# One quarter of four of the down projection split beside and behind the scans, products a scan ahead, last expert in two halves

**Profiler page.** How to read it: one execution, slowest core, us unless ns; L and a number is a source line. 1 busy time by engine, 2 the same in 40 slices (tenths; PEclk the granted TensorE clock), 3 DMA queues, 4 the chain that set the end, 5 groups by cost and what they waited for, 6 DMA issues and landing times.

```text
span 496.3 us, 6148 instructions
## 1 busy us (share of the span) xinstructions
PE 482.4 (97%) x1833; PEld 296.0 (60%) x1833; DVE 353.3 (71%) x685; ACT 317.8 (64%) x540; POOL 230.2 (46%) x252
## 2 busy tenths in 40 slices
PE   8997999999999999999999989999999999999996
PEld 4675775565546546545744745555566555777774
DVE  3889877759964875995486899934759994567644
ACT  3775786676646667564656765545786555787773
POOL 3234532627865162785416168724625873431322
PEclk9999999999999999999999999999999999999999
DMA  8761120058310017640003554111026621002200
GB/s 257 255 232 44 42 64 23 23 158 224 128 42 1 1 44 209 176 126 1 1 3 127 148 166 149 48 65 42 0 92 182 195 65 42 1 0 115 79 1 21
DMA packets 21296, 44.57 MB, mean 90 GB/s; under 512 B 3856, under 2 KB 4240, under 8 KB 21264
## 3 DMA queue, kind: packets, MB, share of 16 engines
q1 hardware_dynamic: 14928, 32.66, 20.7%
q10 hardware_dynamic: 6336, 11.54, 7.8%
HBM read 40.91 MB, written 3.28 MB: 89 GB/s over the span
## 4 chain that ended last, share of the span: by engine, by line
PE 83%; DVE 7%; issue 5%; ACT 3%; POOL 2%; POOLq 0%; ACTq 0%; DVEq 0%
PE Y L354 24%; PE U L331 11%; PE U L335 10%; PE U L334 10%; PE Y L349 4%; PE Y L350 4%; PE Y L351 4%; PE A L423 3%; PE A L415 2%; PE A L409 1%; PE Y L358 1%; DVE hid_lo L742 1%; PE A L382 1%; ACT xnt L521 1%; PE A L442 1%
## 5 line engine op out<-in xcount | busy, mean ns | idle before, releaser
L549 ACT ACTIVATE hid<-U,small 128x512 f32<-128x512 f32 x161 | 110.4, 689 | 95.5 <-PE U L335 95.1
L354 PE MATMUL Y<-hid,w 128*128 128x512 f32 x322 | 164.2, 591 | 0.0
L331 PE MATMUL U<-xhi,w1lo 128*128 128x512 f32 x256 | 160.4, 626 | 1.1 <-ACT hid_hi L547 0.6
L890 POOL TENSOR_TENSOR xT<-xT,gy 128x512 f32<-128x512 f32 x63 | 82.2, 1304 | 157.8 <-DVE gy L751 157.6
L334 PE MATMUL U<-xlo,w1hi 128*128 128x512 f32 x256 | 100.6, 393 | 0.2 <-DVE xlo L683 0.2
L335 PE MATMUL U<-xhi,w1hi 128*128 128x512 f32 x256 | 100.8, 394 | 0.0
L742 DVE TENSOR_TENSOR hid_lo<-hid,hid_hi 128x512 fp32r<-128x512 f32 x95 | 76.1, 809 | 34.6 <-ACT hid_hi L547 34.2
L546 ACT ACTIVATE hid<-U,small 128x512 f32<-128x512 f32 x95 | 65.5, 689 | 40.1 <-PE U L335 36.5
L331 PEld LDWEIGHTS U<-xhi,w1lo 128*128 128x128 f32 x256 | 48.2, 188 | 62.4 <-issue 52.2
L916 POOL TENSOR_TENSOR qs<-q,pool_a 128x512 f32<-128x512 f32 x64 | 76.0, 1187 | 17.4 <-DVE pool_a L791 17.2
L334 PEld LDWEIGHTS U<-xlo,w1hi 128*128 128x128 f32 x256 | 48.4, 189 | 35.5 <-issue 32.4
(11 more groups left out here) (126 smaller groups left out, 511.5 us busy)
## 6 DMA issues: line engine op xcount, KB each, us to landing
G<-gate_dram SPq DMA_DIRECT2D x32, 512.0 KB, 4.3
vb<-v_dram ACTq DMA_DIRECT2D x44, 256.0 KB, 3.4
vb<-v_dram SPq DMA_DIRECT2D x20, 256.0 KB, 4.4
pool_a<-wexp_dram SPq DMA_DIRECT2D x8, 256.0 KB, 6.7
w<-wexp_dram SPq DMA_DIRECT2D x8, 256.0 KB, 6.7
v_dram<-v SPq DMA_DIRECT2D x8, 256.0 KB, 2.2
xnt<-xtok_dram SPq DMA_DIRECT2D x4, 256.0 KB, 4.8
xT<-xT_dram SPq DMA_DIRECT2D x4, 256.0 KB, 7.3
```

Source lines behind the costliest of these rows:

```text
L331: mm(dst, w1lo[:, e, f, :], xhi[:, k % NB, :], start=True, stop=False)
L354: mm(dst, w2[:, g % E, f, :], hid[:, n % HS, :], start=first, stop=final).then_inc(down, 1)
L549: act.activation(hid[:, n % HS, :], U[n % 2][:, :], ACT.Relu, bias=bias).then_inc(h_f, 1)
L890: pool.tensor_tensor(xT[:, h, b, :], xT[:, h, b, :], gy[:, g % 2, :], ALU.add).then_inc(acc, 1)
```

**Timings so far.**

| | before |
|---|---|
| median of 3 runs | 498.45 us |
| the profiled execution's own time | 498.35 us |
| its span in the profile | 496.3 us |
| TensorE busy | 482.4 us (97%) |
| VectorE busy | 353.3 us (71%) |
| ScalarE busy | 317.8 us (64%) |
| GpSimd busy | 230.2 us (46%) |
| TensorE's granted clock, mean | 0.999 |
| chain that ended last, by engine | PE 83%, DVE 7%, issue 5%, ACT 3%, POOL 2% |

**Computes.**

```python
x = x + 0.5 * moe(layernorm(x))
x = x + attn(layernorm(x))
x = x + 0.5 * moe(layernorm(x))

def moe(x):                       # 8 experts, all computed, 2 kept by gates; C = 128, F = 512
    probs = softmax(x @ router_w.T)
    top_w, top_idx = top_k(probs, 2)
    top_w = top_w / (sum(top_w) + 1e-9)
    h = relu(einsum('tc,efc->tef', x, w1) + b1)
    y = einsum('tef,ecf->tec', h, w2) + b2
    return sum over the two of y[top_idx] * top_w

def attn(x):                      # 4 heads, 16 keys and 32 values each
    delta = shifted(x) - x
    z = tanh((x + delta * mu_x) @ W_x1.T)        # low-rank, 5 x 32
    r, w, k, v, g = projections of x + delta * (z @ W_x2 + x_bias)
    for each token t:
        kv = k_t (outer) v_t
        o_t = q_t @ (S + u * kv)
        S = exp(-exp(w_t)) * S + kv
    return (groupnorm(o) * silu(g)) @ W_o.T
```

**Patch.** Of the quarters that fall beside a unit's scans and its tail, the first of every four (of each expert) is now split too, except in the two slots of `LATE`; the other slots keep three of four. VectorE forms the product with the keys for scan m + 1 ahead of scan m, and ScalarE copies the values one scan earlier (a unit's first two copies come in the slot of the first). The routing of blocks 1 to 3 takes five slots, a step each, instead of three. The first three reducing products of a unit stand a slot later, by the table `REDUCE`, and the last where it stood; the second half of the low-rank product, with the wait for the residual, goes one slot back. The up projection runs its product with the low part of x last; the split down projection waits for the low part only ahead of its third product. The last expert's down projection goes as two halves of 256 tokens into two banks, and its combine takes each half by its own semaphore. ScalarE runs the units in reverse order within a slot. The diff, cut to its core:

```diff
--- before.py
+++ after.py
@@ -36,6 +36,7 @@
 T_LG, T_EXP, T_RT = 6, 7, 8
 T_XM, T_Z, T_MUS, T_PR, T_SC = 5, 7, 9, 12, 18
 T_HOLD, SC = T_PR + 3, 20
+REDUCE = (T_SC + 7, T_SC + 12, T_SC + 17, T_SC + 21)
 T_PO = T_SC + SC + 2
 T_VAR, T_OUT = T_PO + 2, T_PO + 8
 MIX = (1, 0, 2, 3, 4)
@@ -63,11 +64,22 @@
     return UNIT[i] + t + (PAUSE[i] if t > T_HOLD else 0)
 
 
+def route_steps(k, t):
+
+    if not 0 <= t < route_slots(k):
+        return ()
+    return (t + 1,) if route_slots(k) == 5 else ((1, 2), (3, 4), (5,))[t]
+
+
+def route_slots(k):
+    return 5 if k in (1, 2, 3) else 3
+
+
 def gates_slot(k, c):
 
     if k == 0 and c < GS // EQ:
         return -1
-    return max(4 * (k * E + (c + 1) * EQ - GS) + 4, PREP[k] + T_RT + 3 if k else 0)
+    return max(4 * (k * E + (c + 1) * EQ - GS) + 4, PREP[k] + T_RT + route_slots(k) if k else 0)
 
 
 def scan_at(t):
@@ -107,10 +119,13 @@
     return 4 * g + {0: 10}.get(g, 7)
 
 
+LATE = (slot_of(2, T_PO) + 1, slot_of(2, T_PO) + 5)
+
+
 def in_parts(n):
 
     scans = any(slot_of(i, T_SC) - 3 <= n < slot_of(i, T_PO if i == UNITS - 1 else T_OUT) for i in range(UNITS))
-    return n >= FC and n % FC < FP and not scans
+    return n >= FC and n % FC < (1 if scans else FP) and n not in LATE
 
 
 def parts_to(n):
@@ -201,7 +216,7 @@
         ln_src, ln_mv, ln_var, ln_rsd, ln_rst, ln_nrm, ln_T = (sem(n) for n in ("ln_src", "ln_mv", "ln_var", "ln_rsd", "ln_rst", "ln_nrm", "ln_T"))
         xn_hi, xn_lo, xa_rdy = sem("xn_hi"), sem("xn_lo"), sem("xa_rdy")
         lg, lg_sub, p_exp, g_row, warm = sem("logits"), sem("logits_sub"), sem("p_exp"), sem("gate_rows_r"), sem("warm")
-        ln_dve, fin = sem("ln_dve"), sem("fin")
+        ln_dve, fin, half_y = sem("ln_dve"), sem("fin"), sem("half_y")
         half_s, hv_r, hr_r, hx_r, hr_p = (sem(n) for n in ("half_s", "hv_r", "hr_r", "hx_r", "hr_p"))
 
         up, h_f, h_lo, down = sem("up"), sem("h_f"), sem("h_lo"), sem("down")
@@ -294,7 +309,7 @@
                     if n == UNIT[i] + T_PR + 1:
                         values(i)
                 for k in range(1, BLOCKS):
-                    if n == PREP[k] + T_RT + 3:
+                    if n == PREP[k] + T_RT + route_slots(k):
                         gates_to_rows(k)
                 for k in range(BLOCKS):
                     for c in range(NQ):
@@ -329,10 +344,10 @@
                     pe.wait_ge(w1lo_s, e + 1)
                 dst = U[n % 2][:, :]
                 mm(dst, w1lo[:, e, f, :], xhi[:, k % NB, :], start=True, stop=False)
+                mm(dst, w1hi[:, e, f, :], xhi[:, k % NB, :], start=False, stop=False)
                 if f == 0 and e == 0:
                     pe.wait_ge(xn_lo, k + 1)
-                mm(dst, w1hi[:, e, f, :], xlo[:, k % NB, :], start=False, stop=False)
-                mm(dst, w1hi[:, e, f, :], xhi[:, k % NB, :], start=False, stop=True).then_inc(up, 1)
+                mm(dst, w1hi[:, e, f, :], xlo[:, k % NB, :], start=False, stop=True).then_inc(up, 1)
 
             def ffn_down(n):
                 g, f = n // FC, n % FC
@@ -340,18 +355,30 @@
                     pe.wait_ge(w2_in[g], 16)
                 if f == 0 and g >= 2:
                     pe.wait_ge(comb, g - 1)
-                dst, first, final = Y[g % 2][:, :], f == 0, f == FC - 1
+                first, final = f == 0, f == FC - 1
+                halves = [(Y[g % 2][:, :], slice(0, NT))]
+                if g == BLOCKS * E - 1:
+                    halves = [(Y[g % 2][:, 0:NT // 2], slice(0, NT // 2)), (A[0][:, 0:NT // 2], slice(NT // 2, NT))]
+                pe.wait_ge(h_f, n + 1)
                 if in_parts(n):
                     at = PARTS.index(n) % PS
                     if g <= E:
                         pe.wait_ge(w2lo_s, g)
+                    for dst, cut in halves:
+                        mm(dst, w2lo[:, g % E, f, :], hid_hi[:, at, cut], start=first, stop=False)
+                    for dst, cut in halves:
+                        mm(dst, w2hi[:, g % E, f, :], hid_hi[:, at, cut], start=False, stop=False)
                     pe.wait_ge(h_lo, parts_to(n + 1))
-                    mm(dst, w2lo[:, g % E, f, :], hid_hi[:, at, :], start=first, stop=False)
-                    mm(dst, w2hi[:, g % E, f, :], hid_lo[:, at, :], start=False, stop=False)
-                    mm(dst, w2hi[:, g % E, f, :], hid_hi[:, at, :], start=False, stop=final).then_inc(down, 1)
+                    for dst, cut in halves:
+                        last = mm(dst, w2hi[:, g % E, f, :], hid_lo[:, at, cut], start=False, stop=final)
+                    last.then_inc(down, 1)
                 else:
-                    pe.wait_ge(h_f, n + 1)
-                    mm(dst, w2[:, g % E, f, :], hid[:, n % HS, :], start=first, stop=final).then_inc(down, 1)
+                    for dst, cut in halves:
+                        last = mm(dst, w2[:, g % E, f, :], hid[:, n % HS, cut], start=first, stop=final)
+                        if len(halves) == 2:
+                            last.then_inc(half_y, 1)
+                    if len(halves) == 1:
+                        last.then_inc(down, 1)
 
             def keep_clock(n):
                 for _ in range(n):
@@ -437,9 +464,10 @@
                 if t == T_Z:
                     pe.wait_ge(small_l, 16)
                     pe.wait_ge(xm_r, i + 1)
+                    mm(A[1][:, :], w(W_X1, P), xm, start=True, stop=True).then_inc(z_p, 1)
+                if t == T_Z + 1:
                     if i >= 1:
                         pe.wait_ge(x_att, i)
-                    mm(A[1][:, :], w(W_X1, P), xm, start=True, stop=True).then_inc(z_p, 1)
                     mm(A[2][0:32, :], w(W_X1 + P, 32), xm, start=True, stop=True).then_inc(z_p, 1)
                 if t == T_MUS:
                     for n in range(3):
@@ -467,8 +495,8 @@
                     pe.wait_ge(e_r, i + 1)
                     pe.wait_ge(u_r, 5 * i + 5)
                     proj(i, 0, W_G, 4)
-                if T_SC + 6 <= t <= T_SC + SC + 1 and (t - T_SC) % 5 == 1:
-                    reduce(i, (t - T_SC) // 5 - 1)
+                if t in REDUCE:
+                    reduce(i, REDUCE.index(t))
                 if t == T_PO:
                     pe.wait_ge(o_r, i + 1)
                     mm(A[0][:, :], const[:, C_CEN:C_CEN + P], o[:, :], start=True, stop=True).then_inc(cen, 1)
@@ -578,10 +606,12 @@
                 h, b = home(i)
                 if t == T_NRM:
                     normalise(LN_ATT[i], A[0])
-                m = scan_at(t + 1)
-                if m is not None:
+                if scan_at(t + 1) == 0:
+                    show(i, 0)
+                if scan_at(t + 1) is not None and scan_at(t + 1) + 1 < VG:
+                    m = scan_at(t + 1) + 1
                     show(i, m)
-                    if m >= 1 and m + VS - 1 < VG:
+                    if m + VS - 1 < VG:
                         fetch(i, m + VS - 1)
                 if t == T_CHN:
                     act.wait_ge(ln_T, LN_ATT[i] + 1)
@@ -635,7 +666,7 @@
                     experts_exp(0)
                 for k in range(1, BLOCKS):
                     prepare(k, n - PREP[k])
-                for i in range(UNITS):
+                for i in reversed(range(UNITS)):
                     attend(i, step_of(i, n))
 
 
@@ -755,11 +786,12 @@
 
                 g = BLOCKS * E - 1
                 h, b = home(BLOCKS - 1)
-                dve.wait_ge(down, (g + 1) * FC)
                 dve.wait_ge(acc, g)
                 for c in range(2):
                     at = slice(c * NT // 2, (c + 1) * NT // 2)
-                    link(dve.scalar_tensor_tensor(out=gy[:, g % 2, at], in0=Y[g % 2][:, at], scalar=w(W_B2 + g % E, 1),
+                    bank = (Y[g % 2], A[0])[c][:, 0:NT // 2]
+                    dve.wait_ge(half_y, c + 1)
+                    link(dve.scalar_tensor_tensor(out=gy[:, g % 2, at], in0=bank, scalar=w(W_B2 + g % E, 1),
                                                   in1=G[:, g % GS, at], op0=ALU.add, op1=ALU.mult))
                     dve.tensor_tensor(xT[:, h, b, at], xT[:, h, b, at], gy[:, g % 2, at], ALU.add).then_inc(fin, 1)
 
@@ -772,15 +804,22 @@
                     ffn_lo(k, A[3])
                 if t == T_LG:
                     route(k, 0)
-                if T_RT <= t < T_RT + 3:
-                    for step in ((1, 2), (3, 4), (5,))[t - T_RT]:
-                        route(k, step)
+                for step in route_steps(k, t - T_RT):
+                    route(k, step)
+
+            def keys_times_values(i, m):
+                n = i * VG + m
+                bank = A[STATE_BANK[m % 3]][:, :]
+                dve.wait_ge(vp, n + 1)
+                dve.tensor_tensor(bank, bank, kk[:, :], ALU.mult).then_inc(kv_r, 1)
 
             def scan(i, m):
                 n, (h, b) = i * VG + m, home(i)
                 bank = A[STATE_BANK[m % 3]][:, :]
-                dve.wait_ge(vp, n + 1)
-                dve.tensor_tensor(bank, bank, kk[:, :], ALU.mult).then_inc(kv_r, 1)
```

(6 more changed lines are left out.)

**Forecast.** The prediction took TensorE to bound the kernel where the change acts. Its sum was 498.4 - 5.8 (splits) - 1 (waits) - 0.4 (tail) + 1.4 (late VectorE) = 492.6 us, range 489.5 to 496.5 us.

**After the run.** The edit saved 1.5% of the run time.

The changed kernel takes 491.43 us (median of 4 runs, 491.33 to 491.54); the kernel before, run beside it, 499.11 us (498.34 to 499.76). The ratio is 0.9847, 95% interval 0.9827 to 0.9866: faster by 7.7 us of 499.1. The forecast was 492.6 us with a range of 489.5 to 496.5 us. The time lies inside, but the terms of the sum do not survive the experiments.

What follows compares the result with a forecast made beforehand.

Steps and rivals of the forecast that it cites:

- TensorE is the bound: In the first scan stretch TensorE is busy for all 36 us, while VectorE has 5.69 us left and ScalarE 16.36 us.
- 29 quarters at 0.2 us, 5.8 us: Down projection: 29 more quarters split, three fp32r products about 0.67 us against 0.85 us for one fp32 quarter, saving 5.8 us.
- 1 us for the waits: On TensorE, reducing products wait 1.3 us for GpSimd, the low-rank product 0.9 us for the residual; 1 us counted as saved.
- small work off the path: The routing spread over five slots was taken as small work off the path, with no term in the sum.
- 0.4 us for the tail: In the tail the first half of the last combine runs under the second half product, saving about 0.4 us.
- The products with the keys, formed a scan ahead, give back 0.18 us a scan on VectorE: VectorE in the scans: about 0.18 us a scan, 2.9 us a unit, given back against about five subtractions, 3.7 us.
- 1.4 us back for a VectorE that is late: Bank copies wait for the scan two before instead of three, so late VectorE reaches ScalarE's relus sooner; 1.4 us added.
- The other side, about 502 us: VectorE bounds the scans, ScalarE then TensorE wait; some 2.5 us lost in each of four units; chance of slower 0.12.

**Why the prediction was right in its time and wrong in its reasons.**

The main cause of the 7.7 us is TensorE's waits that moved work takes away, not the split quarters: with the moves alone 6.1 us of it are there. A kernel with only three things moved (the reducing products a slot later, the second half of the low-rank product with its wait for the residual one slot back, the routing of three blocks over five slots) took 495.55 us. With the other moves too (the subtraction awaited only before the third product of a split quarter, the up projection's low part last, the last expert in halves, ScalarE's units in reverse), it took 493.23 us. That is 6.1 us by its ratio of 0.9877 to the kernel before. In the profiled executions its span is 4.9 us shorter, and TensorE's idle time falls from 13.9 to 9.8 us. About 1 us more is the clock: 12 of 16 executions of the kernel before had a mean granted clock of 0.996 or 0.997 and spans about 1 us longer than those at 0.999, while the kernel with the moves had 0.999 or 1.0. How the gain divides among the single moves was not tried. The products a scan ahead on top gave 492.64 us and the 29 splits 491.43 us.

**TensorE is the bound.** Right: it is busy for 97% of both spans, and what held it up or freed it moved the time.

**29 quarters at 0.2 us, 5.8 us.** The forecast split 29 more quarters at 0.2 us each. The count was right. The size of one was a little high: its own difference, 0.85 less 0.67 us, is 0.18 us, and with an fp32 quarter a slot takes 1.55 us (on TensorE, last up product to last up product), with a split one 1.39 us, so 0.16 us, 4.6 us in all. The failed step is that I counted it nearly in full, with only 1.4 us given back. Measured, the splits brought 1.2 us over the kernel that had everything else: they took 3.6 us off TensorE's busy time (480.9 to 477.3 us) and added 3.0 us to its idle time (9.3 to 12.3 us). The times at which the two kernels reach the same slots show where. At slot 52 the kernel with the splits is 0.53 us behind, at slot 138 it is 2.17 us ahead: it gained 2.7 us, which is 17 quarters at 0.16 us. From 138 to 208, with 12 more quarters, it should have gained 1.9 us more and lost 2.17 - 0.58 = 1.6 us instead, so about 3.5 us were given back in the last two units. In the third unit's scans VectorE was busy for 35.97 of 36 us, where without the splits it was for 34.35 us, and TensorE waited for ScalarE's relus (0.52 and 0.54 us) and, at the end of the third and of the fourth unit, for GpSimd's products with the queries (0.79 and 0.82 us).

**1 us for the waits.** The forecast took 1 us for the reducing products' wait for GpSimd and the low-rank product's wait for the residual. This term was far too small. I counted two waits, 2.2 us on record, and took half; all of TensorE's listed waits before came to about 9 us, and the largest, 2.4 us for a subtraction that VectorE ran behind routing, was not in the sum. The forecast even called the routing small work off the path. It is small, but one slot held eight or so dependent instructions of it, ahead of the subtraction that TensorE needed. At that place two up products in neighbouring slots stood 4.36 us apart before and 2.73 us after; over the 13 slots from there, 1.0 us of this is left.

**0.4 us for the tail.** The last expert in two halves was to give this. Right by the traces: 5.3 us from the last quarter's product to the end before, 4.8 us after.

**The products with the keys, formed a scan ahead, give back 0.18 us a scan on VectorE.** Right as a local size (0.79 us from product to scan before, 0.59 us after) and missed as a lever. While the scans carried no splits it was worth 0.6 us (493.23 against 492.64 us). With the splits in place, taking it away (and with it the copies a scan earlier) cost 14.2 us: 505.65 against 491.43 us. The values of the parts do not add: the splits alone made the kernel before slower by 2.1%, to 509.99 us, with the products ahead 502.09 us.

**1.4 us back for a VectorE that is late.** A part of the mechanism was right and the size too small: about 3.4 us, the 4.6 us that 29 quarters save less the 1.2 us that they brought. The path I named, copies that wait for a scan, then relus, is a part of it; in the changed kernel without the products ahead the largest waits were those of a unit's last reducing products for GpSimd's products with the queries (8.3 us in three waits).

**The other side, about 502 us.** This was the forecast for a VectorE that becomes the bound in the scans. It was a real state of this kernel, one edit away, and worse than forecast: 505.65 us with the splits in and the products not ahead, and the largest waits were for GpSimd and not, as forecast, for the relus. What the forecast lacked is the clock. In the kernel with the products not ahead TensorE idled for 2.55 us, then ran matmuls of 0.39 us in 0.63 us, with a granted clock of 0.91 and 0.52 in two stretches of 3 us, near the lower of its two levels (1.2 of 2.4 GHz), before it was full again. Its mean clock was 0.989 over 504.2 us, against 0.999 before and 1.0 after, so some 5 us of its loss are this. The Trainium skill, "TensorE: Matmul & The Clock Gate", section "HAM oscillation — how this bites in real kernels", describes a TensorE that waits for DMA transfers, is throttled for it and starts its next work cold. The trace agrees on the sequence, with matmuls of 0.63 us for 0.39 us; the waits that the section tells of are longer, about 3 to 5 us, and here one of 2.55 us was followed by it.

So the total was met by luck, because two errors nearly cancelled: the splits were overpaid by 5.8 - 1.4 - 1.2 = 3.2 us, and waits, moves and order were underpaid by 5.4 us (1.4 us forecast with the tail, 6.8 us measured without the splits, by the ratio of 0.9864). The 2.2 us between them are close to the 1.9 us by which the measured change (7.7 us) exceeded the forecast one (5.8 us). The time itself was missed by 1.2 us only, as the kernel before took 499.1 us beside the changed one and not 498.4 us.

**What to carry to other kernels.**

When one engine is busy for 97% of the span, list all of its waits and ask for each what stood ahead of the releaser in its in-order queue: here spreading a chain of small instructions and placing a wait a slot later brought 1.0 and 1.2 us at their places in the traces, and the 29 cheaper products 1.2 us in all. A saving on the bounding engine that is paid for by helpers counts in full only where they have room in that very stretch, so judge it by the fullest stretch. And measure the parts of a change in more than one order: here the same split was worth +1.2 us on top of the rest and -11 us alone.

**What the runs showed of the hardware that was not expected.**

A wait of about 2.5 us on TensorE can cost up to 1.7 us more by the clock that follows. In the eight traces TensorE has nine waits of 2.25 to 2.89 us, and eight of them were followed by matmuls of 0.63 us for 0.39 us; none of the waits of 1.72 us or less was. It does not always happen: the 2.36 us wait at 40 us left the clock at 1.0 in the profiled run of the kernel before, and a wait of 2.4 us at the same place was followed by 0.52 when the splits and the products ahead were added. In most other executions of the kernel before the mean clock was 0.996 or 0.997; that this wait was the place was not traced. What decides between the two was not tried.

VectorE's subtraction takes 0.69 us as a rule and up to 1.78 us; its mean over 124 is 0.79 us. One of the long ones in the changed kernel, VectorE and then GpSimd:

```profile
225.39 1.39 DVE L773 TENSOR_TENSOR hid_lo<-hid,hid_hi 128x512 fp32r<-128x512 f32 x1
...
224.96 1.28 POOL L929 TENSOR_TENSOR xT<-xT,gy 128x512 f32<-128x512 f32 x1
226.18 0.65 POOL L952 COPY carry<-pool_a 128x1 f32<-128x1 f32 x1
```

It starts while GpSimd adds to xT, and ends at 226.78 us, half a microsecond after that addition; GpSimd's copy of one column behind it takes 0.65 us, where others take 0.18 us, and ends just after the subtraction. So either seems to hold up the other. The Trainium skill, "SBUF — State Buffer", section "Who interferes with whom", says that a VectorE instruction with two SBUF inputs contends with a GpSimd instruction that reads SBUF; the trace agrees for these two. The split's subtraction is such an instruction, so it costs GpSimd time as well: its product with the queries has a median of 1.276 us in the changed kernel and of 1.184 us in the one without the new splits. That this is why the reducing products wait longer was not tried by itself.
